# Gathers tied to parts of TensorE's steps, and a comparison operand moved to PSUM, in a two-layer graph network

## What was changed

The place numbers are copied to PSUM once, behind the columns of `ps_m`, and the comparison reads them there. Ahead of each single gather GpSimd now waits for a point in TensorE's work: in the first layer for the window product, the output layer, the two hidden products and each third of the picks' products of the step three pairs earlier; in the second layer for each third of the products of the step six groups earlier. The increment of `s_passed` follows each such wait instead of standing once a group. The groups that are picked and the order of TensorE's matmuls stay. In the first layer the comparison moves ahead of the bias addition on VectorE.

```diff
--- before.py
+++ after.py
@@ -102,6 +102,12 @@
     return kept, {s: [(q, c) for q, c in u if q < len(kept)] for s, u in units.items()}
 
 
+def thirds_of(products):
+
+    n = len(products)
+    return [n * k // 3 - 1 for k in (1, 2, 3)] if n >= 3 else []
+
+
 def plan_pairs(first, last):
 
 
@@ -120,6 +126,8 @@
 PICK0_OF = {group: q for q, (group, _, _) in enumerate(PLAN0)}
 PLAN, PRODUCTS = plan([(s, 10 if s < 0 else 8 if s < UNROLL * NORM_ITER else 7) for s in range(-AHEAD, GROUPS)], GROUPS - 1)
 PICK_OF = {group: q for q, (group, _, _) in enumerate(PLAN)}
+THIRDS0 = {u[k] for u in PRODUCTS0.values() for k in thirds_of(u)}
+THIRDS = {u[k] for s, u in PRODUCTS.items() if s >= 0 for k in thirds_of(u)}
 assert len(PICK_OF) == len(PLAN) and UNROLL * LISTED <= SLOTS and SLOTS % SPLITS == 0
 assert CHUNKS * NP * CB == N and NP <= P and ACCW >= N and ITERS <= P and CB * D <= GE and WIN + D + DE == P
 assert TROWS // P * D <= ACCW and UNROLL * GE <= SRC_AT
@@ -225,8 +233,10 @@
         ps_as = pb("ps_as", [P, H + WIN])
         ps_a = [ps_as[0:WIN, 0:H], ps_as[TALL:TALL + WIN, 0:H]]
         ps_s = [ps_as[0:D, H:H + WIN], ps_as[TALL:TALL + D, H:H + WIN]]
-        ps_m = pb("ps_m", [P, 2, TILES, D])
-        ps_iota = ps_m[:, 0, 0, 0:WIN]
+        ps_out = pb("ps_out", [P, 2 * TILES * D + CHUNKS])
+        ps_m = ps_out[:, 0:2 * TILES * D].rearrange("p (g t f) -> p g t f", g=2, t=TILES)
+        ps_iota = ps_out[:, 0:WIN]
+        ps_places = ps_out[0:NP, 2 * TILES * D:]
         ps_nodes = pb("ps_nodes", [P, GE])
         ps_early = pb("ps_early", [P, CB * D])[:, :]
         ps_picked = [ps[:, 0:CB * D] for ps in (*ps_h, *ps_t)]
@@ -272,7 +282,7 @@
         def layer_sems(n):
             per_slot = {"edges": RING // 2, "window": UNROLL, "rows": RING, "row": PLACED}
             counts = ("onehot", "awin", "stat", "trans", "edgeT", "pre", "h", "msgp", "sum", "msg", "seg", "acc",
-                      "parts", "zeroed", "places", "ten", "picked", "staged", "nodes",
+                      "parts", "zeroed", "places", "third", "ten", "picked", "staged", "nodes",
                       "resid", "square", "var", "std", "rstd", "norm")
             return {**{w: sems(f"s{n}_{w}", k) for w, k in per_slot.items()}, **{w: sem(f"s{n}_{w}") for w in counts}}
 
@@ -545,13 +555,37 @@
             def src_of(i, u, t):
                 return src_all[:, (i * UNROLL + u) * TILES + t:(i * UNROLL + u) * TILES + t + 1]
 
+            def thirds_before(products, step):
+                return sum(len(thirds_of(u)) for s, u in products.items() if 0 <= s < step)
+
+            def in_step(g, k):
+
+                p = g // 2 - 3
+                if k == 0:
+                    wait_for(pool, S0["awin"], p)
+                elif k == 1:
+                    wait_for(pool, S0["msgp"], 2 * p - 4)
+                elif k < 4:
+                    wait_for(pool, S0["pre"], 2 * p - 4 + k)
+                elif k < 7 and p >= 0 and thirds_of(PRODUCTS0.get(p, ())):
+                    pool.wait_ge(S0["third"], thirds_before(PRODUCTS0, p) + k - 3)
+
+            def in_thirds(g, t):
+
+                step = g - 6
+                if step >= 0 and t < 3 and thirds_of(PRODUCTS.get(step, ())):
+                    pool.wait_ge(S1["third"], thirds_before(PRODUCTS, step) + t + 1)
+
             def gathers(S, rows_of, read, i):
                 for u in groups_of(i):
                     g = i * UNROLL + u
-
                     wait_for(pool, S[read], g - RING)
-                    pool.sem_inc(s_passed, 1)
                     for t in range(gathered(S, g)):
+                        if S is S0:
+                            in_step(g, g % 2 * TILES + t)
+                        else:
+                            in_thirds(g, t)
+                        pool.sem_inc(s_passed, 1)
                         gather(edge[:, g % RING, t, D:2 * D], rows_of, src_of(i, u, t), S["rows"][g % RING])
 
 
@@ -827,6 +861,9 @@
                             pe.wait_ge(S["picked"], 2 * q - 1)
                         pe.wait_ge(S["places"], q + 1)
                     for part in range(PARTS):
+                        if part:
+                            if (q, c) in (THIRDS0 if S is S0 else THIRDS):
+                                last.then_inc(S["third"], 1)
                         last = nc.tensor.matmul(banks[q % len(banks)], lhsT=at_place[:, q % PLACED, c, :], rhs=x1_parts[:, c, part, :],
                                                 start=(c == 0 and part == 0), stop=(c == CHUNKS - 1 and part == PARTS - 1))
                     if c == CHUNKS - 1:
@@ -936,6 +973,7 @@
             link(nc.vector.tensor_tensor(rel[:, :, :], dst_t.rearrange("p (g t) -> p g t", t=TILES),
                                          ps_t[0][:, 0:SLOTS].unsqueeze(2).to_broadcast([P, SLOTS, TILES]), ALU.subtract))
             dve.wait_ge(s_const, 16 * N_CONST)
+            link(nc.vector.tensor_copy(ps_places, places_sb[:, :]))
             link(nc.vector.tensor_scalar(res_scale[:, :], res_scale[:, :], 2.0, None, ALU.add))
             def list_places(step):
 
@@ -976,8 +1014,12 @@
 
             def offset_messages(p):
 
+
                 if pair(p):
                     wait_for(dve, S0["msgp"], pair(p)[-1])
+                for q, (_, find, _) in enumerate(PLAN0):
+                    if find == p + 2:
+                        find_places(S0, q)
                 for g in pair(p):
                     add_b2(S0["msg"], g % UNROLL)
 
@@ -1015,9 +1057,6 @@
                 if piece_at(p, 6) is not None:
                     divide(S0, piece_at(p, 6), in_psum(piece_at(p, 6)), feats)
                 offset_messages(p - 2)
-                for q, (_, find, _) in enumerate(PLAN0):
-                    if find == p:
-                        find_places(S0, q)
                 if SPLIT_X <= p < SPLIT_X + PIECES // 2:
                     dve.wait_ge(s_rows_x, 16 * CHUNKS)
                     for h in range(2):
@@ -1035,7 +1074,7 @@
 
                 dve.wait_ge(S["row"][q % PLACED], 16 * turns(q))
                 nc.vector.tensor_tensor(at_place[:, q % PLACED, :, :], place_row[:, q % PLACED, :].unsqueeze(1).to_broadcast([NP, CHUNKS, P]),
-                                        places_sb[:, :].unsqueeze(2).to_broadcast([NP, CHUNKS, P]), ALU.is_equal).then_inc(S["places"], 1)
+                                        ps_places.unsqueeze(2).to_broadcast([NP, CHUNKS, P]), ALU.is_equal).then_inc(S["places"], 1)
 
             def select_rows(S, picks, q, banks):
 
```

## The computation

```python
# layer 0: 48 node features, 32 edge features, hidden width 128
x_i, x_j = x[dst], x[src]
h = relu(concatenate([x_i, x_j, edge_attr_32], axis=1) @ W1 + b1)
x = layernorm(x + segment_sum(h @ W2 + b2, dst))
# layer 1: 48 edge features
m = relu(x[src] + edge_attr_48)
x = layernorm(x + (1 + eps) * x + segment_sum(m, dst))
```

## Baseline

| what | us |
|---|---|
| time, median of 3 runs (lowest, highest) | 3827.97 (3827.58, 3846.7) |
| the profiled execution: its time, its span | 3816.2, 3814.3 |
| busy TensorE (matmuls) | 3522.0 (92%) |
| busy GpSimd | 2926.5 (77%) |
| busy VectorE | 2149.0 (56%) |
| of it the comparison `at_place` (432 times) | 640.0 |
| busy ScalarE | 676.7 (18%) |
| GpSimd between gathers, waiting for nothing that is recorded | 791.2 |
| TensorE waiting for messages of ScalarE (`msg`) | 156.6 |
| TensorE waiting for gathered rows in the first layer | 83.0 |

### One profiled run, no edit

One profiled execution on the slowest core, in us unless ns is written; L12 is line 12 of the kernel. 1 busy time (PEld: TensorE's weight loads), 2 busy tenths in 40 slices (PEclk: granted clock), 3 DMA queues, 4 the chain that ended last, 5 costly groups with the idle time before them and its releaser, 6 DMA issues.

```text
span 3814.3 us, 56486 instructions
## 1 busy us (share of the span) xinstructions
PE 3522.0 (92%) x21170; PEld 2843.2 (75%) x21170; DVE 2149.0 (56%) x4283; ACT 676.7 (18%) x1275; POOL 2926.5 (77%) x2700
## 2 busy tenths in 40 slices
PE   5799999999999999999999998988889888989998
PEld 4577777777777777788777777777777777777887
DVE  2344444444444444444457676777776677666776
ACT  2222222222222222222220000000000000001111
POOL 7777777777777777777747777777777777777776
PEclk8799999999999999998889999999999999999998
DMA  5222222222222222222222222222222222222222
GB/s 118 38 39 40 39 39 38 40 38 40 39 39 42 38 40 38 41 39 41 40 41 50 49 52 49 49 49 52 49 50 52 50 49 49 51 50 51 55 58 49
DMA packets 407402, 178.33 MB, mean 47 GB/s; under 512 B 279172, under 2 KB 406290, under 8 KB 407026
## 3 DMA queue, kind: packets, MB, share of 16 engines
q0 software_dynamic: 86272, 66.43, 12.7%
q1 hardware_dynamic: 318738, 107.75, 12.3%
q10 hardware_dynamic: 2114, 0.49, 0.1%
HBM read 169.43 MB, written 5.00 MB: 46 GB/s over the span
## 4 chain that ended last, share of the span: by engine, by line
POOL 47%; PE 35%; issue 13%; DMA 3%; DVE 1%; POOLq 0%; ACT 0%; DVEq 0%
POOL edge L542 47%; PE ps_early L830 11%; PE ps_m L740 8%; PE ps_h L791 7%; PE ps_t L758 3%; PE ps_as L732 3%; DMA edge<-x,resid_sb 2%; PE ps_as L777 2%; PE ps_nodes L840 1%; DMA edge<-x_dram,resid_sb 1%; POOLq L553 0%; PE ps_early L840 0%; DVE pre L1070 0%; DVE picked L1046 0%; DVE at_place L1037 0%
## 5 line engine op out<-in xcount | busy, mean ns | idle before, releaser
L542 POOL DMA_INDIRECT edge<-x,resid_sb x1438 | 1498.9, 1042 | 443.3 <-issue 413.3
L542 POOL DMA_INDIRECT edge<-x_dram,resid_sb x1258 | 1427.5, 1135 | 428.4 <-issue 377.9
L830 PE MATMUL ps_h<-x_parts,at_place 125*128 125x480 f32 x3080 | 734.1, 394 | 4.6 <-DVE x_parts L1127 4.6
L830 PE MATMUL ps_t<-x_parts,at_place 125*128 125x480 f32 x3040 | 722.1, 393 | 0.0
L830 PEld LDWEIGHTS ps_h<-x_parts,at_place 125*128 125x128 f32 x3080 | 594.5, 195 | 103.5 <-DVE x_parts L1127 4.8
L830 PE MATMUL ps_early<-x_parts,at_place 125*128 125x480 f32 x2520 | 656.3, 412 | 0.0
L830 PEld LDWEIGHTS ps_t<-x_parts,at_place 125*128 125x128 f32 x3040 | 579.3, 194 | 95.9
L1037 DVE TENSOR_TENSOR at_place<-place_row,places_sb 125x1280 fp32r<-125x1280 f32 x432 | 640.0, 1482 | 1.2 <-DMA place_row<-rows_dram 1.1
L830 PEld LDWEIGHTS ps_early<-x_parts,at_place 125*128 125x128 f32 x2520 | 482.0, 191 | 155.9 <-issue 89.2
L732 PE MATMUL ps_as<-edge,msg 128*48 128x48 f32 x6256 | 367.1, 217 | 160.7 <-ACT msg L660 156.6
L732 PEld LDWEIGHTS ps_as<-edge,msg 128*48 128x48 f32 x6256 | 299.3, 128 | 271.2 <-ACT msg L660 174.8
(11 more groups left out here) (63 smaller groups left out, 1802.7 us busy)
## 6 DMA issues: line engine op xcount, KB each, us to landing
e_sb<-e SPq DMA_DIRECT2D x196, 192.0 KB, 2.4
place_row<-rows_dram SPq DMA_DIRECT2D x432, 62.5 KB
edge<-e SPq DMA_DIRECT2D x196, 128.0 KB, 3.2
edge<-x,resid_sb POOLq DMA_INDIRECT x1438
edge<-x_dram,resid_sb POOLq DMA_INDIRECT x1258, 2.5
x_win<-xT SPq DMA_DIRECT2D x391, 9.0 KB
acc<-xT SPq DMA_DIRECT2D x10, 234.4 KB, 9.2
feats<-x SPq DMA_DIRECT2D x10, 234.4 KB
```

The lines of the kernel that those rows point to most:

```text
L542: pool.indirect_dma_start(out=cols, out_offset=None, in_=rows_of, in_offset=bass.IndirectOffsetOnAxis(ap=index, axis=0)).then_inc(done, 16)
L830: last = nc.tensor.matmul(banks[q % len(banks)], lhsT=at_place[:, q % PLACED, c, :], rhs=x1_parts[:, c, part, :], start=(c == 0 and part = ...
```

## On the chip

New time over old: 0.9156, so faster.

The changed kernel takes 3509.36 us (median of 8 runs, 3498.85 to 3513.13) against 3829.86 us for the kernel before in the same series: a ratio of 0.9156, 95% interval 0.9135 to 0.9176. The span of the profiled execution falls from 3814.3 to 3505.8 us, by 308.5 us. Layer by layer, counting from GpSimd's first gather out of the second layer's table: 1987.9 to 1901.9 us for the first layer (86 us less), 1826.4 to 1603.9 us for the second (222.5 us less).

The account below looks back on a forecast made before the run. GpSimd's gathers were taken to bound the second layer, with TensorE's idle time limiting the gain. From 3828 us, 130 us went for the second layer and 30 us for the first: 3668 us, range 3600 to 3750.

Parts of the forecast that it names:

- the sum: Whole kernel: 3828 - 130 - 30 = 3668 us, range 3600 to 3750; faster 0.90, same 0.05, slower 0.05.
- The main cause: VectorE's comparison, reading both operands from SBUF, holds up GpSimd's gathers; with one operand in PSUM it should hold up none.
- the waits bring nothing: GpSimd's new waits gain nothing by themselves: gathers of 1.24 us land long before wanted; while GpSimd lags, waits are already met.
- the strongest case against the change: Waits and increments ahead of 2696 gathers cost GpSimd some 0.15 us each, eating the gain: about 3900 us; slower 0.05.
- the forecast gain: Time expected to go from the kernel: 130 us in the second layer and 30 us in the first.
- the second layer's excess: Second layer's gather time above 940 ns each: 1258 x (1135 - 940) ns = 245 us, four fifths put to the comparison.
- the first's: First layer's gather time above 940 ns each: 1438 x (1042 - 940) ns = 147 us, half put to the comparison.
- the bound by TensorE's idle share: TensorE, busy 360.08 and 383.97 of 400 us, limits the gain to about 180 us (second layer) and 70 us (first).
- a clock that was to sink: TensorE's granted clock in the second layer may sink from 0.98 to the first layer's 0.96, partly why 130 us was taken.
- The comparison's new place: On VectorE, the comparison ahead of the bias addition delays messages by 1.48 us, with most of a step to spare.

## Looking back

### Why the prediction was right in its mechanism and wrong in its size

It expected 3668 us, 3600 to 3750, from gathers that a comparison of VectorE with two SBUF operands no longer holds up; the kernel took 3509.36 us, 91 us below that range and 159 us below the sum.

**The main cause was named rightly.** Moving the place numbers to PSUM is what made the kernel faster. With everything else of the change kept and the comparison reading SBUF again it took 3791.6 us; with PSUM and without any of the new waits 3500.6 us. In the trace of before 430 gathers were held up by a comparison, for 332.6 us; after the change 0.4 us of one gather is all that falls beside a comparison, which still takes 1.48 us. The second layer shows what that is worth: its gathers took 1427.5 us before and 1197.9 us after, the gaps between them 383 us both times, and the layer became 222.5 us shorter.

**That the waits bring nothing was right**, and so was dismissing the strongest case against the change, in which waits and increments cost GpSimd 0.15 us for each gather. The change takes 3509.4 us with them, 3500.6 us without, less apart than the runs of the changed kernel (3498.9 to 3513.1 us), and the gap between two gathers stayed 0.30 us. That case was not worked out well: 2696 times 0.15 us is 404 us, two and a half times the forecast gain of 160 us, and its 3900 us is not that sum.

**The hold-up was sized too small.** The prediction put four fifths of the second layer's excess, some 195 us, and half of the first's, some 73 us, down to the comparison. Counted by the VectorE operation under way at the start of each long gather, it was 231.9 and 100.7 us.

**The step that failed is the bound by TensorE's idle share, together with a clock that was to sink.** The prediction held that at most 180 us could go in the second layer and 70 us in the first, since TensorE was idle for 10% and 4% of their time, and took 130 and 30 us, in part because a busier TensorE might be granted 0.96 instead of 0.98. (4.0% of a layer of 1990 us is 80 us, so the 70 us are too low by its own rows.) The layers gave 222.5 and 86 us. In the second layer the bound never came to hold: GpSimd still gathered without a pause. In the first it held in part: the gathers took 126.6 us less (1498.9 to 1372.3 us), and GpSimd's idle time grew by 40.8 us (443.3 to 484.1 us), mostly waiting for TensorE after 1550 us. TensorE could give more than its idle time because the clock had fallen around its stalls, which so cost more than their length:

- First layer, the work that before did between 200 and 1400 us: 7398 matmuls in 1200 us, which after does in 1200 x 7398 / 8023 = 1106.5 us, 93.5 us less. TensorE's idle time in it fell from 49 us (1200 - 1150.68) to 8 us (9.1 us in 1200, taken for 1106.5), which gives 41. Its time at half clock fell from 116 us to 8 us, and half of that difference is 54. Together 95. The rest of that layer became 7.5 us longer, which leaves the 86.
- Second layer: over the same 9444 matmuls idle time fell from 161.5 us (1988 to 3808 us of before) to 12.6 us (1902 to 3499 us of after), which gives 148.9; time at half clock in the layer fell from 123 to 44 us, of which half is 39.5. Together 188 of 222.5. The remaining 34 us lie in busy time: in TensorE's timeline of before the message sums run as two trains of 0.56 us with a wait between them, after as one of 0.78 us, as below, and this layer's sums were busy for 204.3 us before and 162.5 us after, in part by the clock.

TensorE's timeline in the second layer, before:

```profile
2600.78 0.56 PE L732 MATMUL ps_as<-edge,msg 128*48 128x48 f32 x8
2602.01 0.56 PE L732 MATMUL ps_as<-edge,msg 128*48 128x48 f32 x8 [0.67 <-ACT msg L660]
```

and after:

```profile
2604.82 0.78 PE L766 MATMUL ps_as<-edge,msg 128*48 128x48 f32 x16
```

So the clock of 0.96, which the prediction read in the window from 600 to 1000 us, was read the wrong way round: not as what a busy TensorE is granted, but the mark of a TensorE that stalled. With the stalls gone it is 1.00 there at 397 busy of 400 us. The Trainium skill, page "TensorE: Matmul & The Clock Gate", section "HAM oscillation — how this bites in real kernels", describes this loss, TensorE waiting for a DMA and then running on a halved clock. The trace agrees: all 13 half-clock stretches that began between 200 and 1400 us of before began within a gap or at most 2.5 us after one, and none began there after the change; the waits here, mostly about 2.5 us, are shorter than those of that page's kernel. It isn't so everywhere: between 1500 and 1850 us of after TensorE was busy throughout at a mean clock of 0.88, with each fall shortly behind ten small matmuls that bring sums into place for the norm. No run changed the clock by itself, so the shares given to it are worked out from the traces and not isolated.

**The comparison's new place was only half seen.** The change also moves the comparison ahead of the bias addition in the first layer. The prediction asked whether that delays the messages and found slack; no run shows a loss by it. It missed that the place decides which gathers the comparison and the one-hots meet: with the comparison reading SBUF in the first layer and no waits, that layer still ended 28 us earlier than before, with 84 us of hold-up by these two operations instead of 139. The operand in PSUM, again without the waits, then brought 66 us more, to 1893.4 us. How much the place would count with PSUM already there is open, since PSUM at the old place was not measured.

### What to carry to other kernels

When gathers of GpSimd run back to back with a fixed gap and their mean is above their median, line each long one up with the VectorE operation under way just after its start; if that operation reads two operands from SBUF, a small constant one of them can be copied to PSUM once, in a bank whose other users are already kept apart in time. When a stall of TensorE is taken away, don't bound the gain by its idle time: look at the granted clock around each stall, and add half of the time at half clock that goes with the stalls, but not of what begins with TensorE busy. Pacing transfers that have a ring of eight groups to run ahead in is not worth its instructions unless a run shows so.

### What the runs showed of the hardware that was not expected

- The hold-up lasts until the end of VectorE's operation and then some: the 430 gathers that a comparison held up ended 0.81 to 0.84 us after it, against 0.94 us for a whole undisturbed gather.
- Two SBUF operands are not needed for a hold-up: with the waits taken out, four gathers that started 0.11 us into a copy from SBUF to SBUF (`acc<-zeros`, 48x1250, 0.79 us) took 1.50 us and ended 0.82 us after it.
- The granted clock fell to half with TensorE busy throughout: ten times between 1500 and 1850 us after the change, each 2.1 to 4.0 us after the start of ten small matmuls (`ps_nodes`). Why is open.
- A comparison of 125x1280 elements takes 1480 ns with one operand in PSUM and 1482 ns with both in SBUF: moving the operand cost VectorE nothing.
- More waits on GpSimd cost nothing that could be measured: an increment ahead of each of 2696 gathers, most of them with a wait as well, left the gap between gathers at 0.30 us.
